# Part of the bias column sums moved to POOL in a vision-tower kernel

**Trace summary.** One profiled execution on the slowest core, in us unless ns is written; L12 is line 12 of the kernel. 1 busy time (PEld: TensorE's weight loads), 2 busy tenths in 40 slices (PEclk: granted clock), 3 DMA queues, 4 the chain that ended last, 5 costly groups with the idle time before them and its releaser, 6 DMA issues.

```text
span 290.0 us, 6463 instructions
## 1 busy us (share of the span) xinstructions
PE 257.6 (89%) x2665; PEld 194.8 (67%) x2665; DVE 196.9 (68%) x487; ACT 116.9 (40%) x195; POOL 110.2 (38%) x148
## 2 busy tenths in 40 slices
PE   8999989999998869996886999999999999999800
PEld 5878974655556533334775888888888888888700
DVE  5779949879899987899847366666666666665110
ACT  2455510236860153441104655555555555532100
POOL 8000334000000300000028776777776758555550
PEclk9999999999999999999999999999999999999965
DMA  7999000000000969400112899898899886411120
GB/s 231 316 385 413 20 0 0 2 1 0 2 0 1 341 256 334 181 0 2 41 44 73 290 328 283 263 290 260 260 289 280 273 272 165 105 18 15 18 22 8
DMA packets 18726, 44.11 MB, mean 152 GB/s; under 512 B 5001, under 2 KB 9994, under 8 KB 18698
## 3 DMA queue, kind: packets, MB, share of 16 engines
q1 hardware_dynamic: 13208, 39.97, 39.7%
q0 software_dynamic: 5120, 3.70, 8.3%
q10 hardware_dynamic: 370, 0.03, 0.1%
HBM read 40.07 MB, written 3.61 MB: 151 GB/s over the span
## 4 chain that ended last, share of the span: by engine, by line
DVE 25%; DMA 24%; PE 18%; POOL 16%; issue 9%; ACT 4%; SPq 1%; POOLq 0%; DVEq 0%
DMA out_h<-R,idx 19%; POOL out_h L449 11%; PE ps L1093 6%; DVE R L909 4%; DMA R<-in_wshift 4%; POOL R L439 3%; PE ps L1144 3%; DVE bst L740 2%; PE ps L1048 2%; DVE R L925 1%; DVE R L801 1%; DMA R<-xrows,idx 1%; DVE cands L919 1%; PE ps L1337 1%; DVE h L759 1%
## 5 line engine op out<-in xcount | busy, mean ns | idle before, releaser
L449 POOL DMA_INDIRECT out_h<-R,idx x32 | 53.5, 1671 | 30.2 <-DMA out_h<-R,idx 20.4
L439 POOL DMA_INDIRECT R<-xrows,idx x32 | 39.0, 1219 | 59.1 <-DVE idx L988 49.8
L1010 DVE SCALAR_TENSOR_TENSOR xn<-ps,R 128x432 f32<-128x432 f32 x32 | 19.4, 607 | 39.3 <-ACT R L632 39.3
L1337 PE MATMUL ps<-R 128*128 128x144 f16 x576 | 44.0, 225 | 0.0
L1003 DVE SCALAR_TENSOR_TENSOR R<-ring,R 128x1536 f16<-128x1536 f32 (+1 forms) x32 | 41.9, 1353 | 3.0 <-POOL go L453 3.0
L1337 PEld LDWEIGHTS ps<-R 128*128 128x128 f16 x576 | 36.2, 97 | 2.7 <-issue 0.2
L632 ACT ACTIVATE R<-ps 128x432 f32<-128x432 f32 x32 | 17.0, 530 | 50.0 <-PE ps L1344 50.0
L601 ACT ACTIVATE R<-ring 128x1536 f16<-128x1536 f32 (+1 forms) x32 | 35.5, 1155 | 0.0
L1358 PE MATMUL ps<-xn,ring 128*128 128x144 f32 x192 | 28.1, 295 | 0.3 <-DVE xn L1010 0.3
L1093 PE MATMUL ps<-XW,R 128*128 128x193 f32 (+1 forms) x144 | 26.4, 334 | 0.0
L1144 PE MATMUL ps<-R 64*128 64x280 f32 (+7 forms) x128 | 26.0, 413 | 0.4 <-ACT R L529 0.4
(11 more groups left out here) (207 smaller groups left out, 411.1 us busy)
## 6 DMA issues: line engine op xcount, KB each, us to landing
ring<-in_wexp_gu SPq DMA_DIRECT2D x16, 768.0 KB, 4.7
ring<-in_wexp_d SPq DMA_DIRECT2D x16, 576.0 KB, 7.4
ring<-in_wexp_last SPq DMA_DIRECT2D x16, 384.0 KB, 5.8
R<-in_xwin SPq DMA_DIRECT2D x7, 576.0 KB, 13.3
R<-in_wshift SPq DMA_DIRECT2D x7, 480.0 KB, 12.5
WS<-in_wshared SPq DMA_DIRECT2D x1, 864.0 KB, 16.5
xrows<-xn SPq DMA_DIRECT2D x1, 864.0 KB
out_h<-h SPq DMA_DIRECT2D x3, 288.0 KB, 2.2
```

Of the source, the lines that this page charges most:

```text
L439: g.indirect_dma_start(xg[e][:, hh, :], None, xrows, bass.IndirectOffsetOnAxis(idx[:, 2 * e + hh:2 * e + hh + 1], 0)).then_inc(s_xg[e], 16)
L449: g.indirect_dma_start(out, bass.IndirectOffsetOnAxis(idx[:, 2 * e + hh:2 * e + hh + 1], 0), yo[:, e % YO, hh, :], None, compute_op=ALU.ad ...
L1010: v.scalar_tensor_tensor(hT[:, e % 2, 3 * q:3 * q + 3, :], ps[:, 2 + q, 0:3 * CAP].rearrange("p (m t) -> p m t", m=3), 1.0 / (XSC * WSC), ...
L1337: t.matmul(ps[:, 2 * u + q, CAP * m:CAP * m + CAP], W[:, wx, c:c + 128], x[:, xx, 0, :], start=(m == 0 and y == 0), stop=False, skip_group ...
```

**Timings so far.**

| What | Value |
|---|---|
| median of 3 runs (lowest to highest) | 293.91 us (293.24 to 297.0) |
| profiled execution: time, span in the profile | 291.98 us, 290.0 us |
| busy: PE, DVE, ACT, POOL | 257.6, 196.9, 116.9, 110.2 us |
| the first stage's last matmul on the chain ends | 41.58 us |
| ACT starts on the weights of blocks 0, 1, 2, 3, 4 | 5.13, 7.90, 11.18, 15.82, 18.04 us |
| DVE busy in 20-25, 25-30, 30-35 us | 4.82, 4.79, 4.89 us of 5 |
| PE busy in the same stretches | 5.00, 5.00, 5.00 us |
| POOL instructions between 7.7 and 29.4 us | none |
| granted TensorE clock, each 5 us slice up to 40 us | 1.00 |

**Computes.**

```python
t = t.transpose(0, 2, 4, 3, 5, 1).reshape(B, h * w, p * p * C5)   # 1152 tokens, 3840 values each
mu = jnp.mean(t, axis=-1, keepdims=True)
var = jnp.mean(jnp.square(t - mu), axis=-1, keepdims=True)
tn = (t - mu) * jax.lax.rsqrt(var + 1e-05) * ln_weight + ln_bias
return jnp.einsum('bnk,dk->bnd', tn, proj_weight) + proj_bias
...
```

**Modification.** POOL multiplies the weights of blocks 0, 1, 2 and 4 by the bias (128 x 960 elements each) and adds the four products into one array: four multiplications, three additions. TensorE does `bias_sums` for blocks 3, 5, 6 and 7 alone, and at step `j == 5` five row sums over the pooled array with ones. The two new arrays lie in memory that is not in use in this stage.

```diff
+        POOLED = (0, 1, 2, 4)
...
+        term, pooled = (rf[:, 5 * C * k:5 * C * k + 5 * C].rearrange("p (s c) -> p s c", s=5) for k in range(2))
...
             g.memset(wp[:, :, 0], NEG).then_inc(s_pad, 1)
 
+            pool.wait_ge(s_kc, 16)
+            pool.wait_ge(s_kl, 32)
+            for y, j in enumerate(POOLED):
+                pool.wait_ge(s_ws[j], 16)
+                if y >= 2:
+                    pool.wait_ge(s_pooled, y)
+                to = term if y else pooled
+                g.tensor_tensor(to, Ws[:, j], KCN[:, j, 5:10].unsqueeze(2).to_broadcast([128, 5, C]),
+                                ALU.mult).then_inc(s_term if y else s_pooled, 1)
+                if y:
+                    pool.wait_ge(s_term, y)
+                    pool.wait_ge(s_pooled, y)
+                    g.tensor_tensor(pooled, pooled, term, ALU.add).then_inc(s_pooled, 1)
+
             pool.wait_ge(s_wg, 16)
...
-                    row_sum(0, KCN[0:n, j, 5 + s:6 + s].to_broadcast([n, 32]), Ws[0:n, j, s, :], 5 * NJ)
+                    row_sum(0, KCN[0:n, j, 5 + s:6 + s].to_broadcast([n, 32]), Ws[0:n, j, s, :], 5 * (NJ - len(POOLED) + 1))
...
-            bias_sums(0)
             for s in range(1, 4):
                 pe.wait_ge(s_acc, s)
                 keep_busy(6, 3)
...
                 if j % 2:
                     for k in range(j, min(j + 2, NJ)):
-                        bias_sums(k)
+                        if k not in POOLED:
+                            bias_sums(k)
+                    if j == 5:
+                        pe.wait_ge(s_pooled, len(POOLED))
+                        for s in range(5):
+                            row_sum(0, ones[:, 0:32], pooled[:, s, :], 5 * (NJ - len(POOLED) + 1))
                     weight_sums(j - 1)
                     last = weight_sums(j)
```

More of the change, by code:

```diff
@@ L202, in vit_tower_kernel @@
         s_wa = sem("s_wa")
+        s_term = sem("s_term")
+        s_pooled = sem("s_pooled")
         s_wg = sem("s_wg")
```

**Estimate beforehand.** Up to 18.2 us VectorE's weights bound the first stage, then TensorE to its end. TensorE's savings sum to about zero and block 3's delay moves its rest: 293.9 + 8.5 = 302 us, range 293 to 307.

**After the run.** Run time went up by 2.8%.

The changed kernel takes 303.91 us (median of 4 runs, 301.07 to 307.02) against 294.49 us for the kernel before (4 runs, 293.24 to 297.0) on the same chip. The ratio is 1.028, with a 95% interval from 1.015 to 1.041, so it is slower, but whether by more than 2% isn't settled. The ratios leave out disturbed executions and the medians contain them, so that 1.028 stands for about 8.2 us here and the medians for 9.4. The profiled execution took 301.07 us (span 299.1 us) against 291.98 us (span 290.0 us).

A forecast was written before the change was run, and what follows sets the result against it.

The forecast's parts named there:

- Its mechanism: First stage, before block 3: VectorE waits for POOL's reading instructions as POOL does for VectorE's, so the two alternate.
- the sign: Kernel before, line 415: four tiny POOL copies took 191 to 1383 ns beside VectorE's additions; POOL seems to wait for VectorE.
- How late VectorE becomes: Block 3's weights in the first stage: about 2 us later at 0.85 us per POOL instruction, about 8.5 at 1.7.
- The way to TensorE: First stage from block 3 on: TensorE's rest moves by all of block 3's delay, 8.5 us.
- What TensorE saves: First stage: ten row sums saved at step 3 (-0.85 us), ten added at step 5 (+0.85), sum about zero.
- The 20 instructions saved at step 1: First stage, step 1: 20 row-sum instructions saved before the wait for block 3, giving nothing.
- The rival: First stage: VectorE isn't held, POOL is done before step 5 at about 25 us, 293.7 us; within 2% had 0.38.

**Why the prediction was right.**

The prediction was 302 us with a range of 293 to 307; measured were 303.91 us, by the medians 9.4 us more than before and by the ratio of 1.028 about 8.2 us more, where it had said 8.1 to 8.5. Its mechanism held, and so did its size for VectorE's delay, this in part by luck; its terms for TensorE's savings were mis-sized.

**The main cause** is that VectorE is held while POOL's new instructions read from on-chip memory, and that VectorE feeds the critical path at this place. In the changed kernel a VectorE addition of 419 ns took up to 2254 ns beside POOL, VectorE finished the weights of block 3, one of the eight blocks of pixels, at 26.56 us in place of 18.19, and TensorE's first stage ended 8.06 us later. With POOL's instructions alone, and all of TensorE's old work put back, the kernel was as slow (303.78 against 291.86 us). With POOL writing for about as long in place of reading, not one addition was stretched (422 ns at most) and the ratio to the kernel before fell from 1.028 to 1.008. With POOL reading an array that nobody else uses, additions took up to 1991 ns, so it isn't the common weights; with POOL reading one array in place of two they took up to 1108 ns, beside POOL instructions of 0.99 us. The prediction had read the sign from the other side: in the kernel before, four small copies on POOL took 191 to 1383 ns beside VectorE's instruction of 1.41 us.

The Trainium skill's "SBUF — State Buffer", section "Who interferes with whom", says that a VectorE instruction with two inputs in SBUF, the on-chip memory, contends with a GpSimd instruction that reads SBUF and not with one that only writes it. The runs agree with that rule in both directions: 2254 ns at most beside reads, 422 ns at most beside writes.

**How late VectorE becomes**: forecast were 8.5 us, from six or seven POOL instructions of 1.7 us that alternate with VectorE's, less some idle time; measured were 8.4. The parts in the changed kernel are: block 1's additions 7.24 us for 1.79 (+5.45), the first sum of squares 2.77 for 0.81 (+1.96), block 2's additions 5.14 for 1.78 (+3.36), together 10.8; two waits of 0.77 and 1.52 us that VectorE had before blocks 2 and 3 are gone (-2.3). The two engines did alternate, one VectorE instruction held by each of the seven POOL instructions, all of which fell before block 3. That 8.5 and 8.4 agree so closely is luck: the multiplications took 1.79 to 2.12 us and the additions 2.21, on average 2.03 and not 1.7, while each took only 1.54 us from VectorE (10.8 us by seven), as the first began before VectorE had work and a held addition ended 0.2 us after POOL's instruction and not its full 0.42. The Trainium skill's "GPSIMD Engine Reference", section 3.1, gives 4497 ns for an addition of 2048 elements, which would be 2.1 us for 960 as an estimate; the trace has 2.21.

**The way to TensorE** was followed through block 3 alone: ready 8.4 us late, it moves all the rest. In the changed kernel the way through block 2 is as long: TensorE waited 2.21 us for that block's weights, began its 18 matmuls on them at 23.49 us and was done at 26.70, beside block 3's 26.56. Both ways end together, as they had in the kernel before (18.16 and 18.19).

**What TensorE saves** was forecast as -0.85 us in the column sums at step 3 (before block 3's matmuls) and +0.85 in those at step 5, by 85 ns an instruction, the average of 24. The sum of about zero was nearly right, the terms were mis-sized: the ten instructions fewer at step 3 shortened its sums from 1.98 to 1.64 us, the ten more at step 5 lengthened them from 1.42 to 1.75, both about 0.33 us. The average of a group of 24 was not what ten of them cost; in the timeline these small matmuls overlap (one takes about 330 ns, and 24 took 2.05 us). Another 0.31 us fell at step 7 (1.09 to 0.78 us) with the same number of instructions in another order. From the start of step 3 to the stage's end it is 22.99 us with the pooled array and 23.31 without; so 8.4 us of delay became 8.06 at the stage's end.

**The 20 instructions saved at step 1** (before block 1's matmuls) brought nothing, as forecast, since TensorE then waits for VectorE. But they stood close to being worth something: where POOL only wrote, and block 3's weights came early, TensorE ended block 2 at 16.97 us and block 3 was ready at 16.80, so that there TensorE's earlier start counted.

**The rival**, that VectorE isn't held and the time ends at 293.7 us, fell with the 2254 ns. The two profiled executions differ by 9.1 us, of which the first stage has 8.06. The rest, 1.0 us, is not the held engine's: from the last first-layer matmul of an expert to the last scatter it was 11.7 us in the changed kernel's profiled execution and 10.7 in that of the kernel before, a distance that varies from run to run by more than that.

**What to carry to other kernels.**

An idle engine is not free if its reads hold up the engine that feeds the critical path. Before handing array work to POOL, look at which VectorE instructions run in that stretch, and price each POOL instruction that reads as up to its whole length taken from VectorE too (10.8 of 14.2 us here); writes beside two-input additions stretched none of them. A small instruction whose duration swings with its neighbour's length (191 to 1383 ns for the same copy) is the sign of such a hold. Follow the delay through every wait and not through the last one alone: with two blocks on POOL, VectorE had made good all but 1.5 us by block 3, and the hold had already cost TensorE 4.8 us through block 1 and its clock.

**What the runs showed of the hardware that was not expected.**

**A write holds VectorE's fast instruction.** VectorE's one-input multiplication of 1152 elements took 814 ns alone, 1877 ns beside POOL's memsets of 1.70 us, 1559 ns beside POOL's one-input instructions of 0.99 us, and 2770 ns beside the two-input ones; each time it ended 0.61 or 0.62 us after the POOL instruction that was running when it started. Beside the same memsets the two-input additions were untouched. The Trainium skill's "SBUF — State Buffer", section "Who interferes with whom", names the instructions of VectorE's two-port modes as contending with GpSimd: whoever issues first gets the shared ports for the whole instruction. That this one ran in such a mode is argued from 814 ns for 1152 elements against 1411 ns for the two-input form, and not shown otherwise.

**POOL hardly loses.** Beside VectorE's additions POOL's own instructions nearly kept their length (2209 to 2213 ns for its three additions; 1902 and 1788 ns for multiplications, 1789 for the one that began while VectorE stood idle), while VectorE's were stretched. POOL was busy for 14.2 us with its seven instructions, and 10.8 of them were taken from VectorE, which got in one instruction between two of POOL's. What POOL lost, it lost in the main to VectorE's one-input multiplication: the multiplication that began while that one ran took 2120 ns, and a memset that did so, in the kernel with memsets, 2194 ns in place of 1698.

**TensorE's clock.** In the changed kernel TensorE stood idle from 10.81 to 15.74 us, and from its windows (length; busy us and instructions of PE, PEld, which is TensorE's loading of weights, DVE, ACT and POOL; granted clock, DMA share, GB/s)

```profile
10.00:15.00 5.00, 0.81 (x5) 0.51 (x4) 4.93 (x3) 1.60 (x3) 4.78 (x3) 0.79 1.05 240
15.00:20.00 5.00, 4.26 (x16) 3.67 (x17) 5.00 (x3) 1.97 (x3) 4.78 (x3) 0.53 1.01 390
```

the granted clock was 0.79 and then 0.53 on average, so for most of 15 to 20 us it was at the lower of its levels (1.2 of 2.4 GHz). Block 1's 18 matmul instructions took 4.76 us for 3.21. That cost nothing here, as TensorE waited another 2.21 us for block 2; with two blocks on POOL the same fall lay on the path.

**The tail moves by itself.** From the last first-layer matmul of an expert to the last scatter POOL issues, the profiled executions had 8.6 to 17.9 us (19.1 in the one of 309.29 us with POOL's part alone), and the order of these distances doesn't follow the change: 17.9 us where POOL read one input, whose stage was 1.1 us late, 11.7 us in the changed kernel. By the program the scatters of the experts wait for one another (POOL's timeline, start us and duration us, ends so in the kernel with one input)

```profile
282.66 1.47 POOL L466 DMA_INDIRECT out_h<-R,idx  x1 [2.66 <-issue]
284.43 1.46 POOL L466 DMA_INDIRECT out_h<-R,idx  x1 [0.30 <-issue]
288.51 1.47 POOL L466 DMA_INDIRECT out_h<-R,idx  x1 [2.63 <-issue]
290.29 1.46 POOL L466 DMA_INDIRECT out_h<-R,idx  x1 [0.30 <-issue]
```

one pair every 5.9 us, long after TensorE's last transposes (277.3 us). What sets how far this chain falls behind wasn't tried. A single execution of this kernel is therefore no measure of a change of a few microseconds in the first stage; the marks inside the trace are.
